# Layer norms of a six-part decoder applied with scalar_tensor_tensor in place of tensor_scalar

## What was changed

Each of the four instructions that apply a layer norm computed (src - mean) * root with mean and root as two per-partition scalars. After the change the mean is a per-partition scalar and the root is a second input tensor: a [128, 1] column read 128 times with stride zero. Output, order and waits are as before. Both copies of `norm_apply`, in stage one and stage two, change alike.

```diff
                 def norm_apply(n, dst, src, means, root, before, signal):
                     dve.wait_ge(before.sem, before.at(n, 1))
                     for t in range(TILES):
-                        last = dve.tensor_scalar(dst[:, t, :], src[:, t, :], means[:, t, 0:1], root[:, t:t + 1],
-                                                 ALU.subtract, ALU.mult)
+                        last = dve.scalar_tensor_tensor(dst[:, t, :], src[:, t, :], means[:, t, 0:1],
+                                                        root[:, t:t + 1].broadcast_to([P, D]), ALU.subtract, ALU.mult)
                     last.then_inc(signal.sem, 1)
```

## The computation

```python
    x = _layernorm(x + _L0_attn_ref(x, L0_attn_W_qkv, L0_attn_b_qkv, L0_attn_W_o, L0_attn_b_o), axis=-1)
    x = _layernorm(x + _L0_xattn_ref(x, ctx_1024, ctx_1024, L0_xattn_Wq, L0_xattn_bq, L0_xattn_Wk, L0_xattn_bk, L0_xattn_Wv, L0_xattn_bv, L0_xattn_Wo, L0_xattn_bo), axis=-1)
    x = _layernorm(x + _L0_ffn_ref(x, L0_ffn_weight, L0_ffn_ln_gamma, L0_ffn_ln_beta), axis=-1)
    x = _layernorm(x + _L1_attn_ref(x, L1_attn_W_basis, L1_attn_W_v, L1_attn_b_v, L1_attn_W_o, L1_attn_b_o), axis=-1)
    x = _layernorm(x + _L1_xattn_ref(ctx_1024, x, mask_BxS2_bf1, ...), axis=-1)
    x = _layernorm(x + _L1_ffn_ref(x, L1_ffn_Wg, L1_ffn_We, L1_ffn_be), axis=-1)
```

## The kernel as it stood

| | |
|---|---|
| time, median of 3 | 3065.31 us (3064.0 to 3066.97) |
| the profiled execution | 3066.21 us, its span 3064.4 us |
| TensorE busy | 2674.6 us (87%) |
| VectorE busy | 2001.0 us (65%) |
| ScalarE busy | 1361.4 us (44%) |
| GpSimd busy | 590.9 us (19%) |
| mean granted TensorE clock | 0.962 |
| chain that ended last | TensorE 53%, VectorE 28%, ScalarE 11%, issue 8% |

### Its profile

The page is one execution under the profiler, slowest core; times in us unless marked ns, Lnnn a source line. Parts: engine busy times, 40 slices in busy tenths (PEclk is TensorE's granted clock), DMA queues, the critical chain, the costliest instruction groups (busy, mean ns, idle before and its releaser), DMA issues.

```text
span 3064.4 us, 75565 instructions
## 1 busy us (share of the span) xinstructions
PE 2674.6 (87%) x31472; PEld 1662.6 (54%) x31472; DVE 2001.0 (65%) x4422; ACT 1361.4 (44%) x2371; POOL 590.9 (19%) x584
## 2 busy tenths in 40 slices
PE   6999999999898987379999999999999999998995
PEld 3656666666566665245555555554555555555543
DVE  4787778787878885255566656656665666666554
ACT  2333333333333332045555555555555555555551
POOL 1122222222222221112111211111121111112010
PEclk9999999999999997589999999999999999999997
DMA  1000000000000000000000000000000000000000
GB/s 65 9 9 9 12 9 9 9 9 9 9 9 9 9 5 28 18 5 1 9 1 9 9 2 8 9 9 1 9 9 2 8 9 9 1 9 8 4 2 8
DMA packets 29219, 28.69 MB, mean 9 GB/s; under 512 B 1241, under 2 KB 26081, under 8 KB 28513
## 3 DMA queue, kind: packets, MB, share of 16 engines
q1 hardware_dynamic: 28896, 23.54, 2.5%
HBM read 19.34 MB, written 4.19 MB: 8 GB/s over the span
## 4 chain that ended last, share of the span: by engine, by line
PE 53%; DVE 28%; ACT 11%; issue 8%; POOL 0%; DMA 0%; DVEq 0%; SPq 0%; ACTq 0%; POOLq 0%
PE pb L489 4%; PE pe L507 4%; PE pa L758 3%; PE pa L407 3%; PE pa L706 3%; PE pe L799 3%; PE pc L413 3%; PE pc L679 3%; DVE small L1536 2%; DVE y L1670 2%; DVE small L1589 2%; PE pa L424 2%; PE pc L659 2%; PE pc L727 2%; PE pd L472 2%
## 5 line engine op out<-in xcount | busy, mean ns | idle before, releaser
L1626 DVE TENSOR_TENSOR zt<-pb,sq 128x512 f32<-128x512 f32 x128 | 88.6, 692 | 286.0 <-ACT sq L1092 286.0
L1311 POOL TENSOR_TENSOR sq<-kt 128x512 f32<-128x512 f32 x128 | 133.3, 1041 | 728.5 <-ACT kt L1062 578.9
L1228 POOL TENSOR_TENSOR v<-v,small 128x1024 f32<-128x1024 f32 x64 | 121.8, 1903 | 731.1 <-DVE small L1398 731.1
L706 PE MATMUL pa<-wts,vblk 128*128 128x512 f32 x512 | 248.2, 607 | 12.5 <-ACT v L1077 12.5
L1083 ACT ACTIVATE st<-st,small 128x1024 f32<-128x1024 f32 x128 | 146.7, 1146 | 136.6 <-DVE st L1618 136.6
L1618 DVE TENSOR_TENSOR st<-pc,small 128x1024 f32<-128x1024 f32 x128 | 155.2, 1212 | 78.0 <-PE pc L727 59.2
L1670 DVE SCALAR_TENSOR_TENSOR y<-pe,small,y 128x128 f32<-128x128 f32 x448 | 156.9, 350 | 68.9 <-PE pe L799 55.3
L748 PEld LDWEIGHTS pb<-st,v 128*64 128x64 f32 x4096 | 144.8, 138 | 71.5 <-issue 71.5
L799 PE MATMUL pe<-wts,tx 128*128 128x512 f32 x256 | 150.0, 669 | 36.8 <-ACT kq L1021 14.0
L924 ACT ACTIVATE st<-st 128x1024 f32<-128x1024 f32 x64 | 67.6, 1057 | 248.2 <-DVE st L1390 248.2
L407 PE MATMUL pa<-tT,wts 128*128 128x512 f32 x256 | 140.2, 630 | 40.6 <-issue 22.9
(11 more groups left out here) (238 smaller groups left out, 5851.1 us busy)
## 6 DMA issues: line engine op xcount, KB each, us to landing
x_in<-x SPq DMA_DIRECT2D x16, 256.0 KB, 2.8
c_in<-ctx_t SPq DMA_DIRECT2D x16, 256.0 KB, 2.7
c_in<-ctx SPq DMA_DIRECT2D x16, 256.0 KB, 2.9
out<-zx SPq DMA_DIRECT2D x16, 256.0 KB, 2.4
wts<-weights_a SPq DMA_DIRECT2D x2, 1024.0 KB, 9.2
wts<-weights_b SPq DMA_DIRECT2D x1, 2048.0 KB
wts<-weights_a SPq DMA_DIRECT2D x1, 969.0 KB
wts<-weights_b SPq DMA_DIRECT2D x1, 807.5 KB
```

Of the source, the lines that this page charges most:

```text
L706: last = pe.matmul(pa[:, 512 * h:512 * h + 512], kvt[:, b, :], w("yv", 512 * h, 512 * h + 512), start=True, stop=True)
```

## Timing with the edit

The edit hardly moved the run time (+0.21%).

The changed kernel takes 3073.09 us (median of 12, 3071.25 to 3074.81), the kernel before 3066.84 us beside it (median of 12). The ratio is 1.0021, with a 95% interval of 1.0013 to 1.0028: slower by 6.3 us, within 4 to 9 us. It is an execution of 3071.32 us that was profiled, against 3066.21 us before; the two traces differ by 5.1 us.

The account below looks back on a forecast made before the run. The prediction saw no single limit, but a path from engine to engine often holding the normalising instructions. With 1 us saved and the GpSimd wait staying, it expected 3064 us, no change that matters, in a range of 3054 to 3072.

Parts of the forecast that it names:

- The second tensor costs some 5 ns: All 512 normalising instructions: new form 335 to 350 ns from SBUF, between 4 us less and 4 us more over all.
- a slight edge to the new form: Groups of four normalising instructions, which overlap: the form with one pointer saves 1 us.
- The wait for GpSimd stays: Stage one groups beside a GpSimd instruction: both forms contend, so the wait stays; if it went, up to 28 us back.
- About half of it on the path: Both stages: of the 4 us less to 4 us more over all 512 instructions, about half lies on the path.
- The strongest way to slower: All 512 instructions: new form costs 15 ns more on each from SBUF, all counted, 8 us, 3073 us; slower 0.15.

## Review

### Why the prediction was wrong

The forecast was 3064 us, no change, in a range of 3054 to 3072; the kernel took 3073.09 us, slower by 0.21%. Part of the distance is not the change's: the kernel before took 3065.31 us when the forecast was made and 3066.84 us beside the changed one. The main cause of the loss: the new form makes each iteration of the loop of stage one 0.2 us longer, nothing there absorbs it, and in the longer iterations the TensorE clock falls more often at a place where that costs 1.6 us (in 8 of 13 iterations in place of 6). With the new form in stage one alone the kernel lost 7.0 us (0.14% to 0.33%), with it in stage two alone 0.08% (-0.01% to 0.17%). A copy of one column ahead of the same two norms of stage one, with all norms in the old form, made its iterations 0.27 us longer and cost 8 us (0.17% to 0.35%).

The traces add up. Stage one is a loop whose iterations have two lengths, 72.6 and 74.2 us. From the third to the last start of its line 1374, which opens an iteration, the 13 iterations take 953.56 us before and 959.30 after: 5.7 us. Thirteen times about 0.2 us are 2.6 us, two more long ones 3.2 us. The rest of the trace nearly cancels: 1.4 us less ahead of these iterations and 0.8 us more behind them, where stage two, from its first statistics on, takes 1776.1 and 1775.6 us. The same 13 iterations take 959.4 us with the new form in stage one alone, 955.0 with it in stage two alone and 960.5 with the copy.

Step by step:

- *The second tensor costs some 5 ns, and one pointer less pays for it: 335 to 350 ns from SBUF, with a slight edge to the new form.* The size was inside the bounds (347 ns for 342), the edge pointed the wrong way, and both prices behind it were wrong. The 5 ns were read from instructions with their first input in PSUM (345 and 350 ns). From SBUF, with one pointer each, the old form takes 286 ns and the new one 347: the second tensor costs 61 ns, and the pointer saved is worth 56 (342 less 286). Without any pointer the new form takes 284 ns, 63 less than with one. So saving a pointer and losing the fast pass cancel but for 5 ns. The stride-zero read has no part in it: with a dense tile of ones as second tensor the instruction takes 346 ns. The Trainium skill (VectorE: DVE Perf Modes, section The perf-mode tier table) gives f32 `tensor_scalar` in SBUF twice the rate of `tensor_tensor`, two elements a cycle against one. If the new form goes at the rate of `tensor_tensor`, 64 more cycles of the page's 0.96 GHz clock are an estimated 67 ns; the trace, with 61 ns alone and 63 ns at the median of the held instructions, agrees.
- *The wait for GpSimd stays, so the disturbed groups count like the others.* The wait did stay, but the held instructions lost 63 ns each, not 5. The saved pointer is worth nothing to an instruction that waits, and the slower pass shows in full. The old form ends 80 to 90 ns after the GpSimd instruction that held it, the new one 145 to 153 ns after it, and the new one without any pointer still 145 to 151 ns. 60 held instructions lost 3.6 us, 452 others 1.9 us. This term was missing from the sum.
- *About half of it on the path.* As an average this was near, but it hid two different stages. One more instruction in front of each group showed in full in stage one (0.55 us an iteration for two) and to a quarter in stage two (0.36 us for six). Without the pointer stage two gave back 5.8 us for 20 us less VectorE time, little more than a quarter again. So of the 3.2 us in stage one all counts, of the 4.5 us in stage two about 1 us would by that share, and no run resolves it.
- *The clock was not in the sum at all.* The prediction priced VectorE time one for one. In stage one the time that is lost on top, 3.2 us in the trace, is as large as what the instructions cost themselves. The instructions' own share is about 3.2 + 1 us, which from 3065.31 us stays inside the range; with the clock's 3.2 us it does not. The granted clock in a 4 us stretch of a long iteration was 0.57, in the same stretch of a short one 1.00, and the same matmuls took 1.6 us more there. Each long iteration of the two traces has such a fall, and no short one. The number of long iterations rises with their length: 6 and 7 of 13 where a short one takes 72.6 us, 8 in the three kernels with the new form in stage one (72.8) and with the copy (72.9), 11 with one more instruction in front of each group (73.2).
- *The strongest way to slower: 15 ns more on each of 512, all counted, 3073 us.* The time is right, by accident. The busy time rose by 7.2 us, 14 ns for each of 512, but unevenly: an undisturbed group of four grew by 0.02 us, one with a held instruction by 0.05 to 0.13 us. Stage two hides most of its part, and the clock makes up for that.

What stays open: why the clock falls in one iteration and not in the next, and why a longer iteration moves the falls. Ahead of a fall at 564 us TensorE was busy for 2.32 of 3 us; in the kernel after, a stretch with 2.33 of 3 us (637 to 640 us) was followed by none. The falls of these 13 iterations, with those that cost nothing, number 10 before, 9 after and 11 with the copy, so it is their place that differs in these traces, not clearly their number. The places come from one trace of each kernel and were tested only by adding time. The mean granted clock of all executions points the same way: 0.9623 with the new form in stage one alone against 0.9634 before, where two more falls would make 0.0011. The profiled pair alone (0.962 before, 0.964 after) does not, since falls elsewhere weigh on it too. In the kernel without pointers the iterations no longer have just two lengths (70.5 to 74.1 us, 72.6 at the middle), so the count does not carry over to it.

### What to carry to other kernels

Price a VectorE instruction as pointers plus elements, and do it twice: for one that runs alone, and for one that GpSimd holds, where the pointers are free and only the elements count. Take the price of a second tensor from rows with the same memories: from PSUM it was 5 ns here, from SBUF 61. Take the share on the path for each stage, not for the kernel; one spare instruction in front of the suspected ones measures it. In a loop of matmuls whose iterations have two lengths, look at the granted clock: here a change of 0.2 us in 73 cost twice itself.

### What the runs showed of the hardware that was not expected

- A pointer scalar costs a VectorE instruction 56 to 63 ns when it runs alone (342, 286 and 226 ns for the old form with two, one and none; 347 and 284 ns for the new form with one and none, all 128x128 f32) and nothing when it is held by GpSimd (2319 against 2312 ns, 1125 against 1126 ns).
- With one pointer and 128x128 f32 in SBUF, a second tensor costs 61 ns (347 against 286 ns); a held instruction ends 148 ns after GpSimd's in place of 82 (medians).
- Four instructions that are 0.06 us shorter each can slip ahead of GpSimd: without pointers the wait of about 2 us came in 7 places, not in 15.
- Short falls of the TensorE clock, some 3 us long, cost 1.6 us at two places of an iteration of stage one and some 0.2 us at most at a third, where TensorE has idle time. Dear ones came in 6 of 13 iterations, and in 8 to 11 when an iteration was 0.2 to 0.6 us longer.
